# A Macaron layer on one core: unread products ahead of the in-block contraction, also in tiles 0 to 2

## The chip, the cores and the metric

The kernel runs on one core of a Trainium2 chip. The metric is the device time of one execution in microseconds. The time before is 759.36 us, the median of three runs (756.79 to 760.47).

## The reference

The input x holds 4 batches of 512 tokens of 128 features. It goes through three residual branches, each behind a layer norm:

```python
x = x + 0.5 * ffn(layernorm(x))       # 8 experts, top 2, 128 -> 512 -> 128, gelu
x = x + attn(layernorm(x))
x = x + 0.5 * ffn(layernorm(x))       # the same weights again
```

The middle branch is a recurrence over time. For each batch and each of 16 heads a state S of 2 x 16 numbers is turned by an angle and damped, and corrected by a key and a value:

```python
Sd   = stack([c*S0 + s*S1, -s*S0 + c*S1])
pred = einsum('bhsd,bhd->bhs', Sd, k)
Sn   = Sd + beta * (v - pred)[..., None] * k[:, :, None, :]
```

The results are read with queries, multiplied by gates, projected, group-normed over the whole sequence, gated again and projected to 128 features.

## The kernel before

The tokens are cut into four tiles of 128 time steps of all four batches (512 tokens each). The first feed-forward block works on tiles n = 0 to 3, the attention branch on tiles t = 0 to 3 one tile behind it, and the second feed-forward block on n = 4 to 7, one for each batch, after a group norm that needs all tiles. A feed-forward tile is 32 steps of `chunk(n, q)`: three float32r products of 512 columns (`up`, lines 1039 to 1041), a gelu on ScalarE (line 578), and eight matmul records for `down` three steps later (line 1084). DVE gathers the eight experts in `combine` (line 1633).

In the attention branch a tile is solved in blocks of four steps. For that it needs the dot products of keys with keys and of queries with keys inside a block. DVE forms them as element products in `att_bands(t, i)`, half i of the heads at a time: seven multiplications (line 1740), first three then four in the profile's groups. TensorE adds them up over a head's 16 features in `dots_of(s, i, t)`: four products of 32 columns of weights (line 1225), which the profile shows as eight records, into a bank of PSUM. ScalarE copies that bank out (`dots_out`, line 737), and `att_band` and `att_solve` on DVE use it. `att_bands(t, 1)` writes over the bands of half 0 and so waits for the first contraction. The scan itself (lines 1838 to 1841) is a long row of small DVE operations.

The order of the work is written out by hand for each engine, tile by tile, and each engine runs its own list in order; semaphores join them. TensorE's list puts jobs of the attention branch between chunks of the next feed-forward tile. Two banks (`m_ps`) serve all those jobs in turn, by a list `PLAN`. For half i of tile t the list of TensorE has: in tile 0 `dots_of(-1, 0, 0)` behind chunk 27 of n = 1 and `dots_of(-1, 1, 0)` behind chunk 30; in tile 1 behind chunk 30 of n = 2 and behind chunk 1 of n = 3; in tile 2 behind chunk 30 and behind chunk 34 of n = 3; in tile 3 among the scan's steps.

`stay_warm(signal, value, n, into)` waits for a semaphore and then issues n float32 products of the identity with 512 columns of constants (line 1071), whose result nobody reads; each is two matmul records. The kernel has them already at several places: while DVE scans (`warm_scan`, into `h_ps`), at the group norm, and at the contraction of tile 3, as `WARM_DOTS = [NT - 1]` says, into the contraction's own bank.

```python
def dots_of(s, i, t):
    o = job(f"dots{i}", s)
    if t in WARM_DOTS:
        k = 2 * NPAIR * WARM_DOTS.index(t) + 2 * i
        stay_warm(bands_begun, k + 1, 2, o)
        stay_warm(bands_begun, k + 2, 1, o)
    pe.wait_ge(bands_ready, NPAIR * t + i + 1)
    ...
# att_bands(t, i) on DVE, ahead of the seven multiplications and behind the fourth:
    if t in WARM_DOTS: dve.sem_inc(bands_begun, 1)
    ...
        if t in WARM_DOTS and (x_, o) == BANDS[3]: dve.sem_inc(bands_begun, 1)
```

Of the kernel before, what the change touches and what calls it, by code (L numbers as in the profile page):

```python
# [30 lines left out]
NT = L // P  # L31
# [42 lines left out]
NPAIR = 2  # L74
LAG = 3
STARTS_AT = 9
WARM_DOTS = [NT - 1]
LOGEXP, GELU, TRIG, SILU = "natural_log_exp_and_others", "gelu_and_others", "trig_and_small", "silu_and_others"

class Chain:  # L80
# [17 lines left out]
def macaron(nc, x, cols_d, rows_d, const_d, wr_d, w1_d, w2_d, b2_d, win_d, gw_d, qw_d, ro_d, ow_d, out):  # L98
    with ExitStack() as ctx:
# [237 lines left out]
        def job_full(eng, name, s):  # L337
            eng.wait_ge(m_full, PAT[s, name] + 1)
# [694 lines left out]
        def _(pe):  # L1033
# [34 lines left out]
            def stay_warm(signal, value, n=1, into=hps[0]):  # L1068
                pe.wait_ge(signal, value)
                for _ in range(n):  # L1070
                    nc.tensor.matmul(into[:], ident, const[:].rearrange("p i t -> p (i t)"), start=True, stop=True)  # L1071
# [17 lines left out]
            def job(name, s):  # L1089
                job_begin(pe, name, s)  # L1090
                return bank(name, s)
# [124 lines left out]
# [5 lines that stand above are left out]
# [340 lines left out]
        def _(dve):  # L1561
# [168 lines left out]
            def att_bands(t, i):  # L1730

                dve.wait_ge(turned_ready, 4 * (t + 1))
                if i > 0:
                    job_full(dve, f"dots{i - 1}", t - 1)
                if t in WARM_DOTS:
                    dve.sem_inc(bands_begun, 1)
                kk, qq = (T[:, 4 * i:4 * i + 4].rearrange("p g (n i) -> p g n i", i=BLK) for T in (kTt, qTt))
                for x_, o in BANDS:
# [3 lines left out]
                    if (x_, o) != BANDS[-1]:  # L1742
                        chm.add(ins)
                    if t in WARM_DOTS and (x_, o) == BANDS[3]:
                        dve.sem_inc(bands_begun, 1)
# [495 lines left out]
```

## Time and profile before

| | |
|---|---|
| three runs | 756.79, 759.36, 760.47 us |
| profiled execution | 759.25 us |
| its span, first to last instruction | 757.5 us |
| PE busy | 681.1 us, 90% |
| DVE busy | 458.6 us, 61% |
| ACT busy | 389.5 us, 51% |
| POOL busy | 85.4 us, 11% |
| mean granted TensorE clock | 0.955 of full |

All times are microseconds from the span's start, durations of groups too. PE is TensorE, DVE VectorE, ACT ScalarE, POOL GpSimd. "L1740" is a line of the kernel. A granted clock of 1.00 is 2.4 GHz, one of 0.50 is 1.2 GHz; a mean between them is a stretch that held both. In a timeline row the first number is the start, the second the time from the first start to the last end of the group, then engine, line, operation, written and read tiles, shapes and the number of records. A bracket at its end tells how long the engine idled before it and who released it. The bands lie in the tile `prod`.

### The profile page before, as it was taken

What the parts mean: (1) busy time and instruction counts of PE and PEld (TensorE: products, weight loads), DVE (VectorE), ACT (ScalarE), POOL (GpSimd) and SP (SyncE); (2) the same over time, 40 slices, a digit from 0 to 9 for tenths busy, and PEclk for the clock granted to TensorE, in tenths of its full rate; (3) what the DMA queues carried; (4) which work ended last, traced back from release to release, by engine and by line L of the source; (5) the groups of instructions that cost most, each with busy time, mean ns of one, the idle gap of its engine ahead of it and who ended that gap; (6) DMA issues with size and microseconds to landing.
All of it is one profiled execution on the core that took longest, in us unless ns stands there. A gap on an engine that the chain in (4) does not pass through costs nothing.

```text
span 757.5 us, 11233 instructions
## 1 busy us (share of the span) xinstructions
PE 681.1 (90%) x4022; PEld 544.7 (72%) x4022; DVE 458.6 (61%) x1631; ACT 389.5 (51%) x666; POOL 85.4 (11%) x113
## 2 busy tenths in 40 slices
PE   4999999999999999979793586967999999999997
PEld 3899669877688776877452443234899899999897
DVE  4313226589899898978988998863342434434311
ACT  2544557966569854785654530011543543543542
POOL 2246101210011310020400300001010000000000
PEclk9999899999999999999897698977999999999999
DMA  6120010000000001000000010001000200200000
GB/s 202 57 71 1 1 42 15 1 0 15 29 15 1 1 1 39 5 0 1 1 29 1 17 39 1 0 0 43 1 1 1 56 1 1 56 1 1 15 1 15
DMA packets 17766, 14.76 MB, mean 19 GB/s; under 512 B 1384, under 2 KB 14384, under 8 KB 17712
## 3 DMA queue, kind: packets, MB, share of 16 engines
q1 hardware_dynamic: 17712, 14.05, 6.4%
q8 instruction: 32, 0.52, 0.3%
q14 instruction: 22, 0.18, 0.1%
HBM read 9.86 MB, written 4.19 MB: 19 GB/s over the span
## 4 chain that ended last, share of the span: by engine, by line
PE 38%; DVE 18%; issue 2%; ACT 1%; POOL 1%; DVEq 0%; POOLq 0%; ACTq 0%
PE y_ps L1084 17%; PE h_ps L1039 5%; PE h_ps L1041 4%; PE h_ps L1040 4%; DVE pr L1838 2%; DVE pr L1840 2%; DVE X L1841 2%; DVE cb L1839 2%; DVE prod L1740 1%; PE m_ps L1234 1%; PE m_ps L1132 1%; PE m_ps L1253 1%; DVE qT L1856 1%; PE m_ps L1123 1%; DVE rL L1858 1%
## 5 line engine op out<-in xcount | busy, mean ns | idle before, releaser
L1084 PEld LDWEIGHTS y_ps<-w,hb 128*128 128x128 f32 x2048 | 265.1, 192 | 29.5 <-ACT hb L578 9.4
L1084 PE MATMUL y_ps<-w,hb 128*128 128x128 f32 x2048 | 268.6, 276 | 6.3 <-ACT hb L578 6.2
L578 ACT ACTIVATE hb<-h_ps,cols 128x512 f32<-128x512 f32 x256 | 170.1, 688 | 157.3 <-PE h_ps L1041 156.6
L1039 PE MATMUL h_ps<-xh,w1h 128*128 128x512 f32 x256 | 125.7, 491 | 0.0
L1633 DVE SCALAR_TENSOR_TENSOR acc<-y_ps,comb,acc 128x128 f32<-128x128 f32 x240 | 67.4, 344 | 85.1 <-PE y_ps L1084 84.2
L1040 PE MATMUL h_ps<-xh,w1l 128*128 128x512 f32 x256 | 102.4, 400 | 0.0
L1041 PE MATMUL h_ps<-xl,w1h 128*128 128x512 f32 x256 | 102.3, 400 | 0.0
L547 ACT ACT_TABLE_LOAD x57 | 73.1, 1283 | 1.8 <-PEq L2233 0.8
L1071 PE MATMUL h_ps<-const 128*128 128x512 f32 x82 | 46.9, 695 | 14.1 <-DVE X L1841 10.6
L1041 PEld LDWEIGHTS h_ps<-xl,w1h 128*128 128x128 f32 x256 | 49.3, 192 | 11.8
L1039 PEld LDWEIGHTS h_ps<-xh,w1h 128*128 128x128 f32 x256 | 50.1, 196 | 5.3 <-ACT hb L578 1.7
L1040 PEld LDWEIGHTS h_ps<-xh,w1l 128*128 128x128 f32 x256 | 50.0, 196 | 2.4 <-issue 1.0
L1071 PEld LDWEIGHTS h_ps<-const 128*128 128x128 f32 x82 | 15.3, 212 | 43.0 <-DVE X L1841 27.9
L1838 DVE TENSOR_TENSOR pr<-X,G 128x68 f32<-128x68 f32 x128 | 37.5, 293 | 5.3
L1626 DVE TENSOR_TENSOR acc<-xin,m_ps 128x512 f32<-128x512 f32 x8 | 5.5, 688 | 53.9 <-PE m_ps L1065 53.6
L1840 DVE TENSOR_TENSOR pr<-X,cb 128x80 f32<-128x80 f32 x128 | 33.2, 260 | 4.4
L1841 DVE TENSOR_REDUCE X<-pr 128x16 f32<-128x80 f32 x128 | 30.5, 238 | 4.4
L1839 DVE TENSOR_REDUCE cb<-pr 128x4 f32<-128x68 f32 x128 | 28.7, 224 | 4.4
L1132 PE MATMUL m_ps<-xg,cw 128*128 128x512 f32 x64 | 28.9, 603 | 0.0
L618 ACT ACTIVATE xnT<-X 128x256 f32<-128x256 f32 x8 | 5.4, 674 | 44.5 <-DVEq L1845 44.5
L411 POOL TENSOR_SCALAR rstd<-mv 128x4 f32<-128x4 f32 x12 | 3.2, 266 | 189.6 <-DVE mv L1581 189.6
L411 POOL TENSOR_SCALAR grs<-gvr 128x2 f32<-128x2 f32 x4 | 0.9, 230 | 201.5 <-DVE gvr L1911 201.5
(308 smaller groups left out, 900.1 us busy)
## 6 DMA issues: line engine op xcount, KB each, us to landing
w1s<-in_w SPq DMA_DIRECT2D x8, 256.0 KB, 3.2
gated<-zt SPq DMA_DIRECT2D x4, 512.0 KB, 3.7
gk<-gated SPq DMA_DIRECT2D x4, 512.0 KB, 4.6
xin<-in_x SPq DMA_DIRECT2D x4, 256.0 KB, 2.8
residual<-rs SPq DMA_DIRECT2D x4, 256.0 KB, 2.3
rs<-residual SPq DMA_DIRECT2D x4, 256.0 KB, 4.8
out_x<-xr SPq DMA_DIRECT2D x4, 256.0 KB, 2.4
win<-in_win SPq DMA_DIRECT2D x1, 400.0 KB, 3.3
```

The source lines that it names most:

```text
L547: nc.scalar.preload_act_table_set(name)
L578: nc.scalar.activation(hb[:, q % HBUF, :], hbank(n, q)[:], ACT.Gelu, bias=col("b1", q)).then_inc(gelu_done, 1)
L1039: nc.tensor.matmul(o, wh_, xh_, start=True, stop=False)
L1040: nc.tensor.matmul(o, wl_, xh_, start=False, stop=False)
L1041: return nc.tensor.matmul(o, wh_, xl_, start=False, stop=True)
L1071: nc.tensor.matmul(into[:], ident, const[:].rearrange("p i t -> p (i t)"), start=True, stop=True)
L1084: ins = nc.tensor.matmul(yps[e % YBANKS][:, b * D:(b + 1) * D], hb[:, q % HBUF, b * P:(b + 1) * P], w2[:, e, hc, :], start=(hc == 0 and b ...
L1633: ins = V.scalar_tensor_tensor(dst[:, b, :], yps[e % YBANKS][:, b * D:(b + 1) * D], comb[:, b, e:e + 1], acc[:, b, :], ALU.mult, ALU.add)
L1838: ch.link(V.tensor_tensor(pr1[:], X[:, n, :, BLK].unsqueeze(1).broadcast_to([P, BLK, W1E]), G[:, n], ALU.mult))
L1839: ch.link(V.tensor_reduce(cb[:, n, 0:BLK], pr1[:], AX, ALU.add))
L1840: ch.link(V.tensor_tensor(pr2[:], X[:, n, 0:HD, :], cb[:, n, :].unsqueeze(1).broadcast_to([P, HD, BLK + 1]), ALU.mult))
L1841: ins = V.tensor_reduce(X[:, (n + 1) % NB, 0:HD, BLK], pr2[:], AX, ALU.add)
```

## The change

The list of tiles whose contraction gets unread products ahead of it grows from the last tile to all four:

```diff
-WARM_DOTS = [NT - 1]
+WARM_DOTS = list(range(NT))
```

Through it `dots_of` issues for tiles 0 to 2 too, ahead of each contraction and in the bank that the contraction then overwrites, two products of 512 columns after the first event of `bands_begun` and one after the second; and `att_bands` makes these events for these tiles. The index of a tile in the list moves the numbers of the four events that tile 3 waits for from 1-4 to 13-16; their meaning stays. The orders on all engines are as they were.

## Rows read from the trace of the kernel before

**Rows 1.** Page, 40 slices of the span: PE's clock in tenths

```profile
PEclk9999899999999999999897698977999999999999
```

**Rows 2.** Windows: stretch, length, busy time of PE, PEld, DVE, ACT, POOL; clock

```profile
100.00:160.00 60.00, 59.87 (x395) 50.15 (x393) 34.31 (x126) 45.96 (x84) 7.04 (x5) 1.00 0.06 19
160.00:230.00 70.00, 67.96 (x394) 53.83 (x393) 63.27 (x219) 42.88 (x81) 7.15 (x10) 1.00 0.05 16
230.00:300.00 70.00, 68.15 (x408) 52.40 (x409) 62.88 (x226) 51.19 (x91) 11.32 (x10) 1.00 0.03 9
300.00:358.00 58.00, 52.02 (x340) 44.82 (x340) 49.54 (x176) 41.17 (x73) 3.87 (x2) 0.97 0.02 6
```

**Rows 3.** Chain that ended last, 330 to 375 us: start, time, what

```profile
349.95 1.88 PE m_ps L1225 x8
...
351.96 0.27 DVE prod L1740
```

**Rows 4.** Timeline of PE, 359 to 363 us: four unread products and what follows

```profile
359.23 3.70 PE L1071 MATMUL h_ps<-const 128*128 128x512 f32 x8
362.76 0.27 PE L1428 MATMUL m_ps<-const,rL 128*128 128x128 f32 x1
```

**Rows 5.** Timeline of PE: the six contractions of tiles 0 to 2

```profile
146.57 1.92 PE L1225 MATMUL m_ps<-prod,hsel 128*32 128x512 f32 x8
...
153.80 1.92 PE L1225 MATMUL m_ps<-prod,hsel 128*32 128x512 f32 x8
...
246.34 1.92 PE L1225 MATMUL m_ps<-prod,hsel 128*32 128x512 f32 x8
...
259.17 1.92 PE L1225 MATMUL m_ps<-prod,hsel 128*32 128x512 f32 x8
...
349.88 1.92 PE L1225 MATMUL m_ps<-prod,hsel 128*32 128x512 f32 x8
...
357.38 1.92 PE L1225 MATMUL m_ps<-prod,hsel 128*32 128x512 f32 x8
```

**Rows 6.** Timeline of DVE: the last four band products, tile 0 twice, tile 2

```profile
141.84 1.79 DVE L1740 TENSOR_TENSOR prod<-xc,w1s 128x512 f32<-128x512 f32 x4
...
151.29 1.80 DVE L1740 TENSOR_TENSOR prod<-xc,w1s 128x512 f32<-128x512 f32 x4
...
353.08 1.81 DVE L1740 TENSOR_TENSOR prod<-xc,w1s 128x512 f32<-128x512 f32 x4
```

**Rows 7.** Timeline of DVE: the split of n = 2, the copy of `retT`, bands of tile 2

```profile
157.14 0.43 DVE L1596 CAST xh<-xT 128x512 fp32r<-128x512 f32 x1 [1.96 <-PE h_ps L1041]
...
270.14 0.28 DVE L1880 COPY retT<-m_ps 128x128 f32<-128x128 f32 x1
...
351.96 1.20 DVE L1740 TENSOR_TENSOR prod<-w1s 128x384 f32<-128x384 f32 x3 [0.84 <-PE m_ps L1225]
```

**Rows 8.** Timeline of PE: the router's product, the transposition for `retT`, a stall

```profile
252.75 0.24 PE L1039 MATMUL m_ps<-wrh,xh 128*128 128x8 f32 x1 [0.52 <-DVE xl L1598]
...
268.96 0.30 PE L1379 MATMUL m_ps<-const,ret 128*128 128x128 f32 x1 [0.29 <-ACT X L604]
...
328.08 2.08 PE L1084 MATMUL y_ps<-w,hb 128*128 128x128 f32 x8 [3.81 <-ACT hb L578]
```

**Rows 9.** Timeline of ACT: the doubling of xk in tile 2

```profile
366.73 1.06 ACT L741 ACTIVATE xk<-xk 128x1024 f32<-128x1024 f32 x1 [0.34 <-POOL xk L501]
```

**Rows 10.** Timeline of DVE: the seven band products of tile 3's second half

```profile
441.38 1.20 DVE L1740 TENSOR_TENSOR prod<-w1s 128x384 f32<-128x384 f32 x3 [0.28 <-issue]
...
442.49 1.78 DVE L1740 TENSOR_TENSOR prod<-xc,w1s 128x512 f32<-128x512 f32 x4
```

**Rows 11.** Windows around two stretches of lower clock, columns as in rows 2

```profile
327.00:332.00 5.00, 3.92 (x17) 3.74 (x18) 4.42 (x20) 4.94 (x13) 0.00 (x0) 0.66 0.00 0
371.00:381.00 10.00, 7.77 (x14) 3.61 (x15) 9.17 (x22) 4.75 (x9) 0.00 (x0) 0.66 0.00 0
```

## The prediction

> **What bounds the kernel now.** I read the page's slices first, then busy time by stage, then the chain, then the six places that the change touches. In the slices the clock of PE is full up to about 360 us but for one slice near 80 us [rows 1]. By stage: from 100 to 160 us PE is busy for 59.87 of 60 us, while DVE has 34.31; from 160 to 300 us PE idles 2.04 + 1.85 us in 140 us and DVE is at 90%; from 300 to 358 us PE idles 5.98 us [rows 2]. So tile 0's attention is bound by PE, and in tiles 1 and 2 PE and DVE are both nearly full, with little slack on either. The chain that ended last reaches back only to 300 us; in it stands the first contraction of tile 2, with the band products of DVE right behind it [rows 3]. What bounds 140 to 300 us has to be read from who waits for whom.
>
> **The change part by part.** In `dots_of` of tiles 0 to 2 each of the two contractions gets three unread products ahead of it: two once DVE begins the bands of that half, one once four of its seven band products are out. That is 6 places, A to F in order of time, and 18 products. On DVE there are 2 more increments per half, 12 in all.
>
> Price of a product: ahead of the scan of tile 2 four of the same form run back to back at full clock, from 359.23 us to the transposition behind them at 362.76 us: 3.53 / 4 = 0.88 us each [rows 4], so 2.65 us for three.
>
> Is it hidden? Only if PE waits for the bands. It doesn't, at any of the six. At A the bands end at 141.84 + 1.79 = 143.63 us and PE begins the contraction at 146.57; at B 153.09 against 153.80; at F 354.89 against 357.38 [rows 5, 6]. B is the tightest of the six. The bands of the second half wait for the first contraction, so B's move later too, but by no more than PE does, and PE stays behind them. All three signals are thus up when PE arrives, and the products are plain work in PE's queue. Behind each stand the contraction, then all later work of PE; ScalarE's copy-out of the dots (and every gelu behind it in its order), DVE's second half of bands, the lanes.
>
> A and B (tile 0): 2.65 + 2.65 = 5.3 us. DVE's `ffn_split` stands at 157.14 us after 1.96 us of idle, released by PE's `up` products, which are queued behind B [rows 7]; from there DVE runs almost without a gap to 229 us [rows 2]. PE and DVE both move by 5.3 and nothing gives it back.
>
> C (tile 1): 2.65 us less 0.52: PE later idled 0.52 us at the router's product, waiting for DVE's split [rows 8]; as the split is itself held by an `up` product behind C, but for less than C adds, that wait closes. 2.1 us.
>
> D (tile 1): 2.65 us, and C's 2.1 before it, make PE 4.8 us late. What takes it over is DVE's copy of `retT` at 270.14 us [rows 7]; PE's transposition for it ended at 268.96 + 0.30 = 269.26, so DVE had 0.88 us to spare [rows 8]. DVE becomes 4.8 - 0.9 = 3.9 us late. From there to 328 us DVE leads: PE stalls at 328.08 for 3.81 us, on a gelu that ScalarE holds back until DVE's rates are there [rows 8]. PE's surplus of 0.9 us drowns in that stall. So C and D give 3.9 us together, D 1.8.
>
> E (tile 2): 2.65 us. DVE already waits 0.84 us for this contraction [rows 7], and the chain runs through it [rows 3]: nothing covers it.
>
> F (tile 2): PE goes on to four products, the transposition and the turns of gk without a gap [rows 4], ScalarE follows PE, and its doubling of xk, on which PE waits next, had stood 0.34 us for POOL [rows 9]. 2.65 - 0.34 = 2.3 us. Bounds: 0, if DVE and POOL lead here, and 2.65. I take 2.3, as the row of the doubling is the nearest one.
>
> DVE's increments: tile 3 has them already, and its seven band products take 442.49 + 1.78 - 441.38 = 2.89 us [rows 10], those of tile 2 without them 354.89 - 351.96 = 2.93 us [rows 6, 7]. No cost.
>
> Clock: the products run where the clock is full, so they can raise nothing at A to E. Two half-speed stretches lie near: 5 us at a mean of 0.66 hold 5 x 0.34 / 0.5 = 3.4 us at 1.2 GHz, around 330 us, right after the stall of 3.81 us, and 10 us at 0.66 hold 6.8 us, around 376 us [rows 8, 11]. At most half of that, 1.7 + 3.4 = 5.1 us, could be won, and one more stretch like the smaller would lose 1.7. I take zero: the first stall is shortened by 0.9 us of 3.81 only, and F's products end some ten microseconds before the second stretch, behind them the same four products as before.
>
> Sum: 5.3 + 3.9 + 2.65 + 2.3 = 14.2 us. The profiled execution took 759.25 us (span 757.5 and 1.75 around it), next to the median of 759.36; so 759.25 + 14.2 = 773.4 us. Its own range: 11.9 (F free) to 15.9 (nothing absorbed), 771.1 to 775.2 us.
>
> The Trainium skill, "TensorE: Matmul & The Clock Gate", section "Why this matters for your kernels", advises against idle gaps between bursts of products, since the clock then drops; by it alone filler work pays. The rows have full clock at each stage that holds A to E [rows 2], but for the stretch after the stall, which lies between D and E. What that rule could give at most is the first rival.
>
> **The rivals.** (1) The clock pays back: the products, or the shifted times, keep both half-speed stretches at 2.4 GHz. For: both lie on or next to the chain and follow stalls of PE. Against: no product is put into either stall. 773.4 - 5.1 = 768.3 us; with F hidden too, 766.0.
>
> (2) Dearer: no absorption, and one more half-speed stretch of 3.4 us somewhere on the chain: 759.25 + 15.9 + 1.7 = 776.9 us. For: PE and DVE are tight on each other, and stretches fall differently in each execution. Against: the small waits of rows 8 and 9 are real.
>
> (3) Not slower: PE's delay comes back in PE's own idle time, since DVE and ScalarE don't follow it. The place is the hand-over at 157.14 and 270.14 us: if DVE could run on there, PE would have its idle of 160 to 358 us, 2.04 + 1.85 + 5.98 = 9.9 us [rows 2], to catch up, and with rival 1's clock the cost is 15.9 - 9.9 - 5.1 = 0.9 us: 760.2 us. It decides from the point where DVE no longer waits for PE at these two places. Against: DVE's wait of 1.96 us is on PE, and the 0.88 us of slack is less than one place adds [rows 7, 8].
>
> That the products might wait on wrong events is excluded by the code: tile t uses events 4t + 1 to 4t + 4, and DVE makes four for each tile; tile 3 keeps its own four under higher numbers.
>
> **How the numbers follow.** Forecast 773.4 us, chance 0.61; rival 1 0.15; rival 2 0.17; rival 3 0.07. Of rival 3 I put 0.02 at faster by over 0.5% and 0.05 within. Half a per cent is 3.8 us, about what a measurement of this kernel can tell from no change (its three times lie 3.7 us apart). Slower by over 0.5%: 0.61 + 0.15 + 0.17 = 0.93. The range reaches from just under rival 1 with F hidden to just over rival 2: 765.5 to 777.5 us.
>
> **What would show it.** The chain or PE's timeline after: at each of A to F six records of L1071 into m_ps, back to back over some 2.65 us, the contraction right behind; tile 0's split on DVE at about 162.4 us; the `retT` copy at about 279.3 us; PE's stall near 337 us shortened to about 3 us; tile 2's first contraction at about 361.7 us; everything from 380 us on moved by 14.2. Wrong, if PE waits between the second and third product (then bands were late and part is hidden), if DVE's times move by less than PE's at 157 us, or if the two half-speed stretches are gone or have company.

## The result, and the profile after

The changed kernel takes 773.97 us in the median (773.38 to 777.19, four runs), the kernel before 759.60 beside it: a ratio of 1.0216 (95% interval 1.0185 to 1.0248). It is slower. The profiled execution took 774.1 us, 14.85 more than that of before; its span is 772.3. The page's slices, which answer to [rows 1]:

```profile
PEclk9999899999999999999999598987999999999999
```

Up to 360 us the clock's picture is as before. Behind it the slices stand at 9 up to 425 us, where before had 8, 9 and 7: a stretch at half speed near 376 us of before is half as long here, and a long one that began near 407 us begins near 422 (0.66 over 405 to 410 us before, over 420 to 425 us here), later by as much as the rest. The changed kernel's timeline of PE has, ahead of each of the contractions of [rows 5], six records of L1071 (two for each of the three products) without a gap between them, and the contraction right behind:

```profile
148.10 2.74 PE L1071 MATMUL m_ps<-const 128*128 128x512 f32 x6
150.77 1.92 PE L1225 MATMUL m_ps<-prod,hsel 128*32 128x512 f32 x8
...
157.90 2.74 PE L1071 MATMUL m_ps<-const 128*128 128x512 f32 x6
160.57 1.92 PE L1225 MATMUL m_ps<-prod,hsel 128*32 128x512 f32 x8
...
253.02 2.74 PE L1071 MATMUL m_ps<-const 128*128 128x512 f32 x6
...
268.20 2.74 PE L1071 MATMUL m_ps<-const 128*128 128x512 f32 x6
...
338.43 1.16 PE L1084 MATMUL y_ps<-w,hb 128*128 128x128 f32 x8 [3.52 <-ACT hb L578]
...
360.16 2.74 PE L1071 MATMUL m_ps<-const 128*128 128x512 f32 x6
362.83 1.92 PE L1225 MATMUL m_ps<-prod,hsel 128*32 128x512 f32 x8
...
370.23 2.74 PE L1071 MATMUL m_ps<-const 128*128 128x512 f32 x6
...
380.21 1.17 PE L1106 MATMUL m_ps<-const,gk 128*128 128x128 f32 x8 [1.21 <-DVE rT L1869]
```

No place has an idle time in brackets: no signal was late, so nothing of the products lies in a wait. The stall of 3.81 us [rows 8] is still there with 3.52. The last line has a wait that before did not have, of which more below. To read by how much the work moved, I compare the start of the same DVE instruction in both traces and call such an instruction a mark. DVE's timeline of the same execution, with the marks of [rows 7] and two more:

```profile
146.66 0.23 DVE L1761 TENSOR_SCALAR turns<-m_ps 128x64 int32<-128x64 f32 x1 [1.42 <-PE m_ps L1195]
...
163.92 0.43 DVE L1596 CAST xh<-xT 128x512 fp32r<-128x512 f32 x1 [5.96 <-PE h_ps L1041]
...
280.99 0.29 DVE L1880 COPY retT<-m_ps 128x128 f32<-128x128 f32 x1 [0.61 <-PE m_ps L1379]
...
365.04 1.19 DVE L1740 TENSOR_TENSOR prod<-w1s 128x384 f32<-128x384 f32 x3 [3.56 <-PE m_ps L1225]
...
417.11 0.23 DVE L1661 TENSOR_SCALAR n<-n 128x128 f32<-128x128 f32 x1
```

and the rows of the kernel before, on DVE, for the marks that were not shown:

```profile
145.03 0.23 DVE L1761 TENSOR_SCALAR turns<-m_ps 128x64 int32<-128x64 f32 x1 [1.41 <-PE m_ps L1195]
...
399.75 2.29 DVE L1660 TENSOR_REDUCE n<-prod 128x128 f32<-128x2048 f32 x1 [0.22 <-ACT prod L677]
402.07 0.23 DVE L1661 TENSOR_SCALAR n<-n 128x128 f32<-128x128 f32 x1
```

Read as shifts against before: 1.63 us already at 146.66, ahead of the first product; 6.78 at the split (163.92 - 157.14), so tile 0 gave 5.15; 10.85 at `retT` (280.99 - 270.14), so tile 1 had added 4.07; 10.36 ahead of E; 13.08 at tile 2's second bands, so E gave 2.72; 15.04 at 417.11, so F gave 1.96. At the end of the span it is 14.8 (772.3 - 757.5). (Tile 1 in the end gave 10.36 - 6.78 = 3.58.) The three tiles give 5.15 + 3.58 + 4.68 = 13.4 us. The chain that ended last, which answers to [rows 3], now holds E and F, with a small product of DVE that was not in it:

```profile
360.32 2.58 PE m_ps L1071 x6
362.90 1.88 PE m_ps L1225 x8
...
370.39 2.58 PE m_ps L1071 x6
372.97 1.88 PE m_ps L1225 x8
...
377.90 1.94 DVE dots L1818
```

The first 1.63 us are no part of the change: they are there before its first product, and in the experiments the same mark stands anywhere from 1.7 us earlier to 1.5 later. Two things that no edit touches make up these differences. The start: DVE's split at 67.70 us of before comes 1.4 to 3.4 us later in every other trace. And the clock: over 80 to 90 us it is 0.66 in before and 0.68 or 0.69 in the changed kernel, x3, x4, x9 and x10, but 1.00 in x1, x2, x5, x6, x7 and x8, and these six come 3.1 us earlier across that stretch.

### The profile page after: what moved, and what is told of

Same layout as the page of the kernel before. It is cut to its first block, busy times and chain, and to the rows that moved or that the text cites. A ratio compares the mean times of both kernels' runs of the same rounds, so it can differ in the third digit from the quotient of the medians.

```text
span 772.3 us, 11315 instructions
## 1 busy us (share of the span) xinstructions
PE 694.6 (90%) x4058; PEld 549.9 (71%) x4058; DVE 458.6 (59%) x1631; ACT 389.2 (50%) x666; POOL 82.0 (11%) x113
## 4 chain that ended last, share of the span: by engine, by line
PE 47%; DVE 18%; ACT 3%; issue 2%; POOL 0%; DVEq 0%; ACTq 0%
PE y_ps L1084 19%; PE h_ps L1039 5%; PE h_ps L1041 5%; PE h_ps L1040 5%; DVE pr L1838 2%; DVE pr L1840 2%; DVE X L1841 2%; PE m_ps L1132 2%; DVE cb L1839 2%; PE m_ps L1071 1%; PE m_ps L1123 1%; PE m_ps L1106 1%; PE m_ps L1234 1%; PE m_ps L1253 1%; PE m_ps L1225 1%
## 5 line engine op out<-in xcount | busy, mean ns | idle before, releaser
L1071 PE MATMUL h_ps<-const 128*128 128x512 f32 x82 | 47.0, 697 | 14.2 <-DVE X L1841 10.8
L1071 PEld LDWEIGHTS h_ps<-const 128*128 128x128 f32 x82 | 15.4, 212 | 43.1 <-DVE X L1841 27.8
L1132 PEld LDWEIGHTS m_ps<-xg,cw 128*128 128x128 f32 x64 | 12.2, 194 | 15.8 <-issue 15.8
```

The lines of the kernel that those rows point to most:

```text
L1132: ins = nc.tensor.matmul(o[:].rearrange("p (b t) -> p b t", b=B), cw[:, c * KS + j], xg[:, c, :, j:j + P], start=(j == 0), stop=(j == KS - 1))
```

## The experiments

Each differs from the kernel before by the edit shown. Shifts are those of DVE's marks against the trace of before, with the shift at the mark ahead of the edit taken off.

**Each tile alone.** The edit of x1; x2 has `[1, NT - 1]` there, x3 `[2, NT - 1]`:

```
-WARM_DOTS = [NT - 1]
+WARM_DOTS = [0, NT - 1]
```

> Unread products at tile 0 (A, B) and, as before, tile 3. Theory (the products are work in PE's queue, 0.88 us each, less what later waits give back): 6 x 0.88 = 5.3 us, nothing given back, 1.007 of before. Rival 'hand-over' (DVE and ScalarE don't follow PE, PE's idle time takes it up): under 1 us. Rival 'clock': the same 5.3 us less up to 5.1 if both later half-speed stretches go.

Measured: 763.32 us, ratio 1.0068 (1.0046 to 1.0089). Tile 0's split on DVE:

```profile
162.62 0.43 DVE L1596 CAST xh<-xT 128x512 fp32r<-128x512 f32 x1 [5.95 <-PE h_ps L1041]
```

5.48 us later than before, of which 0.33 stood ahead of the products: 5.15 again, DVE waiting on PE all the while. The hand-over rival, by which DVE would run on there, falls at this line.

> Unread products at tile 1 (C, D) and tile 3. Theory: 5.3 less 0.52 (router's product) less 0.88 (slack at the retT copy) = 3.9 us, 1.005 of before; in the trace DVE's times at 300 us move by 3.9 and PE's stall behind gelu is 0.9 us shorter. Rival 'hand-over': PE's stall of 3.8 us takes up nearly all, under 1 us. Without any absorption: 5.3 us.

Measured: 762.70 us, 1.0044 (1.0022 to 1.0066). By the marks tile 1 gives 4.1 us at `retT` and 3.56 at 300 us:

```profile
272.53 0.29 DVE L1880 COPY retT<-m_ps 128x128 f32<-128x128 f32 x1 [0.62 <-PE m_ps L1379]
...
302.44 0.69 DVE L1667 TENSOR_TENSOR rs<-rs,m_ps 128x512 f32<-128x512 f32 x1
```

(shifts 2.39 and 1.85, with -1.70 ahead of the first product). Some 0.5 us come back between the two.

> Unread products at tile 2 (E, F) and tile 3. Theory: 2.65 at E and 2.3 at F, 5.0 us, 1.0065 of before; if F is hidden behind POOL and DVE 2.65 us. With tile 0 and tile 1 alone it should add up to the whole change, 14.2 us. Rival 'clock': the half-speed stretch near 376 us goes and 3.4 us come back, 1.6 us.

Measured: 762.56 us, 1.0062 (1.0038 to 1.0086). The mark at 402.07 moves to 408.09, by 6.02 with 1.44 ahead: 4.58 us. The three ratios add up to 0.0068 + 0.0044 + 0.0062 = 0.0174, times 759.4 = 13.2 us, beside 13.4 by the marks of the changed kernel. Each ratio is known to some 0.0022 only; by the marks the three give 5.15 + 3.56 + 4.58 = 13.3. The tiles add, and none pays for another.

**Twice and a third as many products.** Six at each place in x4, whose edit is shown, and one in x8, with 1 and 0 in place of 4 and 2; `WARM_DOTS` is `list(range(NT))` in both:

```
-                    stay_warm(bands_begun, k + 1, 2, o)
-                    stay_warm(bands_begun, k + 2, 1, o)
+                    stay_warm(bands_begun, k + 1, 2 if t == NT - 1 else 4, o)
+                    stay_warm(bands_begun, k + 2, 1 if t == NT - 1 else 2, o)
```

> All four tiles, at the six places of tiles 0 to 2 twice the products (four and two in place of two and one). Theory (price by the product, fixed slack): 6 x 5.3 - 1.74 = 30.1 us over before, 1.040. Rival 'price by the place' (the extra waits, the switch to other weights and back, not the streaming): as with the single dose, about 14 us, 1.019. Proportional with no fixed slack: 28.8 us, twice the measured 14.4.

Measured: 787.31 us, 1.0379 (1.0348 to 1.0410). By the marks 10.29 us in tile 0, 8.70 in tile 1, 8.88 in tile 2, 27.9 in all. On PE, place A:

```profile
147.96 5.32 PE L1071 MATMUL m_ps<-const 128*128 128x512 f32 x12
```

Tile 0 gives 10.29 / 12 = 0.858 us for one product, as 5.15 / 6 did. In tile 1 the second dose costs 8.70 - 3.56 = 5.14 = 6 x 0.857, all of it, so what tile 1 swallows does not grow with the dose: 6 x 0.858 - 3.56 = 1.6 us. In tile 2 E gives 5.29, again the whole second dose over 2.72, but F 3.59 beside 1.96: only 1.63 of its second 2.57. A price for the place, whatever is in it, falls.

> All four tiles, at the six places of tiles 0 to 2 one product in place of three. Theory with the price of 0.858 us that the doubled dose showed and the slacks as forecast (0.5, 0.9 and 0.3 us, each used up by one product or less): A, B and E 0.86 each, C 0.34, D 0.3, F 0.5, together 3.8 us, 1.005 of before. Rival 'proportional to the dose': 14.4 / 3 = 4.8 us. Rival 'price by the place': 14 us.

Measured: 761.95 us, 1.0044 (1.0021 to 1.0067). Tile 0 gives 1.72 us = 2 x 0.86; tile 1 only 0.30 of its 1.72, as the slack takes 1.42 of it; tile 2 1.37, of which E 1.01 and F 0.36. A cost in proportion (3.56 / 3 = 1.2 in tile 1) falls. Between 325 and 345 us, where it has no product, the clock was lower in this execution (0.83, before 0.91), and the marks moved by 1.03 us across it; that is left out of these figures.

**The same product in a real stall.** PE stands still for 3.8 us ahead of 328 us [rows 8]. In x5 four products fill most of that; x6 adds the two lines at the end of the edit, which put three into waits around 370 us:

```
-            for q in range(17, 21):
+            for q in range(17, 20):
                 chunk(3, q)
+            up(3, 20)
+            wait_freed(pe, "turn_q0", 1)
+            stay_warm(FREE["turnx"], 1, 4, bank("logs", 1))
+            down(3, 17)
...
             lanes_of(2, "xm", xk, xk_ready, 6)
+            stay_warm(xk_ready, 6, 2)
             xnorm(2)
+            stay_warm(xr_ready, B * 4, 1)
```

> The kernel before, with four unread products put into one real stall of PE: where it waits 3.8 us for a gelu of n = 3 near 328 us, into the bank of the job that comes next. Theory (filler costs nothing where PE idles, and helps where the clock would fall): the products are hidden but for about 0.1 us, the half-speed stretch of 3.4 us behind the stall goes, at most 1.7 us less, about -1.5 us on the chain. Rival 'clock falls anyway': within 0.3 us of before. Rival 'filler always costs its stream': +3.4 us.

Measured: 755.72 us, 0.9964 (0.9947 to 0.9981): faster than both kernels. Its timeline of PE, and its window, which answers to the first of [rows 11]:

```profile
324.37 3.59 PE L1071 MATMUL m_ps<-const 128*128 128x512 f32 x8
...
328.35 1.16 PE L1084 MATMUL y_ps<-w,hb 128*128 128x128 f32 x8 [0.38 <-ACT hb L578]
```

```profile
327.00:332.00 5.00, 4.62 (x29) 3.57 (x28) 4.32 (x21) 4.96 (x11) 0.00 (x0) 1.00 0.00 0
```

The stall of 3.81 is 0.38 us: the products end that much ahead of the gelu, which comes when it came before (328.35 against 328.08, with 0.28 of start). The clock behind them is 1.00 instead of 0.66; over 325 to 345 us it is 1.00 in x6 and x10 too, which hold the same products, and 0.91 in before. DVE's next wait on PE shrinks by it: the mark of 338.17 us comes 1.60 us earlier, close to the 3.4 / 2 = 1.7 that full clock can save there.

> As the run with the first stall filled, and three more products in the gaps ahead of and behind the transposition of xr in tile 2 (near 372 us), where the second half-speed stretch lies. Theory: both stretches go, -1.5 and up to -3.4 us, about -4 us together. Rival 'clock falls anyway': the three products cost about 1 us where their gaps of 1.89 and 0.78 us are too short at half speed, so 0 to +1 us.

Measured: 755.78 us, 0.9962 (0.9947 to 0.9978), no better than x5. The window that answers to the second of [rows 11]:

```profile
371.00:381.00 10.00, 9.23 (x22) 3.75 (x22) 8.86 (x31) 4.24 (x7) 0.00 (x0) 1.00 0.00 0
```

The low clock is gone there too, yet from 338 to 402 us x6 gains 0.51 us and x5, which keeps half of it (0.83 in this window), 0.56. DVE shows why: in the row of 399.75 us of before it waits 0.22 us for that chain, and for its copy of `retT` ahead of it 0.48. PE can come earlier by more than these, and DVE then leads.

**None at all**, tile 3's products taken away too:

```
-WARM_DOTS = [NT - 1]
+WARM_DOTS = []
```

> The kernel before with no unread products at any contraction, tile 3 included. At tile 3 DVE's bands end 1.9 us before PE begins the first contraction and at the same time as PE the second. Theory (queue work): the first three products of tile 3 cost PE 1.9 us, but DVE isn't waiting for them there, and the second three are hidden; 0 to -1 us, plus whatever the clock does. Rival 'they keep the clock': without them half-speed reaches further into 433 to 450 us, +1 to +3 us.

Measured: 759.11 us, 1.0014 (0.9997 to 1.0032), no difference that can be told from none. In tile 3 PE waits for the bands, and without the products its contractions show it:

```profile
434.13 1.92 PE L1225 MATMUL m_ps<-prod,hsel 128*32 128x512 f32 x8 [0.94 <-DVE prod L1740]
...
444.06 3.58 PE L1225 MATMUL m_ps<-prod,hsel 128*32 128x512 f32 x8 [2.56 <-DVE prod L1740]
```

The second, behind a wait of 2.56 us, runs at half speed (3.58 instead of 1.92): over 440 to 450 us the clock is 0.83 instead of 1.00, as the rival of this run said, and PE's next work comes 0.7 us later. By 506 us that is gone, but not by anything tile 3 does: sixteen records of L1234 at 502 us took 2.02 us in this execution and 3.64 in that of before, and 2.02 in x1, x3 and x5 too, which have tile 3's products. So what the products keep where the cover is real is about 0.7 us in the trace; whether it reaches the end isn't shown, as the interval holds anything from nothing to 2.4 us.

**F alone**, as its cost was the least understood:

```
-WARM_DOTS = [NT - 1]
+WARM_DOTS = [2, NT - 1]
...
-                    stay_warm(bands_begun, k + 1, 2, o)
-                    stay_warm(bands_begun, k + 2, 1, o)
+                    stay_warm(bands_begun, k + 1, 0 if (t, i) == (2, 0) else 2, o)
+                    stay_warm(bands_begun, k + 2, 0 if (t, i) == (2, 0) else 1, o)
```

> Three products at F alone (second contraction of tile 2), none at A to E. Theory of the prediction: F costs its 2.58 us less the 0.34 us that the doubling of xk had stood for POOL, 2.2 us: 759.2 + 2.2 = 761.4 us, ratio 1.003; PE's transposition for rT moves by 2.58, and DVE's copy of rT behind it by as much. Rival, POOL in the way: in the changed kernel POOL's 1.93 us on xk stood just ahead of DVE's copy of rT, and F's cost came from there; with E gone DVE and POOL aren't moved, so POOL's xk (364.70 us before) begins only behind DVE's last product on dots (362.64), that product keeps its 0.21 us, and the path through DVE moves by 2.6 at most. If POOL made F dear, F alone is cheaper than with E. Free (0, the lower bound), if DVE and ScalarE lead here: ratio 1.000.

Measured: 762.26 us, 1.0043 (1.0019 to 1.0066). By the marks, with 3.16 us ahead of F: `rT` is copied 6.74 us later, so 3.58 from F, and the mark of 399.75 us moves by 5.06, so 1.90 in the end. The rival of this run, that DVE's product on dots keeps its 0.21 us once E is gone, fell. DVE's timeline of this kernel, and the start of POOL's record beside it:

```profile
366.20 0.28 DVE L1808 TENSOR_TENSOR dn<-mL 128x96 f32<-128x96 f32 x1 [2.10 <-ACT mL L586]
...
368.00 1.83 DVE L1818 TENSOR_TENSOR dots<-xn,dn 128x32 f32<-128x32 f32 x1
369.88 0.29 DVE L1869 COPY rT<-m_ps 128x128 f32<-128x128 f32 x1
...
371.66 1.11 DVE L1655 TENSOR_SCALAR xa<-acc,mv,rstd 128x128 f32<-128x128 f32 x4
```

```profile
367.79 1.98 POOL L501 TENSOR_TENSOR xk<-kv,tail 128x1024 f32<-128x1024 f32 x1 [0.24 <-POOL rms L414]
```

What it did in the kernel before, on DVE and on POOL:

```profile
362.64 0.21 DVE L1818 TENSOR_TENSOR dots<-xn,dn 128x32 f32<-128x32 f32 x1
...
364.93 2.61 DVE L1655 TENSOR_SCALAR xa<-acc,mv,rstd 128x128 f32<-128x128 f32 x4
```

```profile
364.70 1.99 POOL L501 TENSOR_TENSOR xk<-kv,tail 128x1024 f32<-128x1024 f32 x1 [0.24 <-POOL rms L414]
```

F holds back the dots, so ScalarE's copy-out of them and its copy to `mL` right behind in its queue; DVE waits 2.10 us for that copy and reaches L1818 just when POOL has begun on xk, by 0.21 us here. The small product then ends with POOL's (368.00 + 1.83 = 369.83 against 367.79 + 1.98 = 369.77). Before, the same work of POOL held DVE's `xa` instead: 2.61 us there, 1.11 here. So 1.6 us are lost on the path to `rT`, and 1.5 given back a few instructions later.

**The products ahead of tile 2's scan taken away**, on top of x5; their waits stay:

```
+                n = 0 if s == 2 else 1
                 for k in range(4 if s == NT else NB - 4, NB - 1):
-                    stay_warm(scan_state, NB * (s - 1) + k + 1)
-                stay_warm(starts_ready, 2 * s)
+                    stay_warm(scan_state, NB * (s - 1) + k + 1, n)
+                stay_warm(starts_ready, 2 * s, n)
```

> The kernel before with four unread products moved into the stall of 3.8 us (as in the run that filled this stall alone, 755.7 us) and, further, without the four unread products ahead of the scan of tile 2 that the kernel before has; their waits stay. They hold PE from 359.23 to 362.76 us, 4 x 0.858 = 3.4 us. Theory: what a product costs is decided by who is late next. DVE reaches the copy of rT by its own order at 362.85 us and waited only 0.29 us for PE's transposition, so taking the products away gives back 0.3 us there, and up to 0.9 where PE's turns of xk waited on ScalarE: 755.0 to 755.5 us, ratio to the kernel before 0.995. Rival, a product costs its whole stream wherever PE doesn't wait: 755.7 - 3.4 = 752.3 us, ratio 0.991. Rival, they keep the clock: without them a further stretch at half speed appears near 365 us, worth 1.7 us or more: 757.4 us, ratio 0.998.

Measured: 756.98 us, 0.9971 (0.9952 to 0.9991), not to be told from x5's 0.9964. Its timeline of PE (the edit moves the lines: L1226 is L1225 of before, L1433 L1428, L1874 L1869), and a window:

```profile
357.22 1.92 PE L1226 MATMUL m_ps<-prod,hsel 128*32 128x512 f32 x8
360.90 0.30 PE L1433 MATMUL m_ps<-const,rL 128*128 128x128 f32 x1 [1.76 <-ACT cb L588]
361.90 0.71 PE L1106 MATMUL m_ps<-const,gk 128*128 128x128 f32 x4 [0.70 <-ACT gk L741]
363.05 2.63 PE L1106 MATMUL m_ps<-const,gk 128*128 128x128 f32 x12 [0.43 <-DVE rT L1874]
```

```profile
360.00:370.00 10.00, 7.19 (x38) 5.94 (x39) 9.40 (x33) 7.27 (x13) 7.56 (x8) 0.83 0.01 2
```

Of the 3.4 us of PE 2.9 turn into waits for ScalarE and DVE (1.76 + 0.70 + 0.43); `rT` is copied 0.27 us earlier, as its wait of 0.29 said, and at 402 us the gain over before is 2.0 us beside x5's 2.2 (each with its own start taken off). "Its whole stream" (ratio 0.991, or 0.993 with 1.7 us of clock on top) lies outside the interval, and so, by a little, does the forecast 0.995. The rival of the clock came about in part: 0.83 in this window, 1.00 in before and in x5, so 3.4 us at half speed. Behind it PE waits 0.52 us for ScalarE's xk, 0.96 in x5, which takes up most of that. The four products thus cost nothing that could be measured, ten microseconds behind place E, where three cost 2.7; whether they also gain something by the clock (0.998 lies inside the interval) stays open.

## Why the prediction was right, and where it wasn't

**The cover.** That PE doesn't wait for the bands at any of the six places held: no idle time within or behind any of the groups of three. Each product held PE in full, and doubling them (x4) added in full at A to E. At F it didn't, of which below.

**The price** was mis-sized by a little: 0.88 us from [rows 4] took in the hand-over to the transposition; doubled and single runs give 0.858. A place costs 2.57 us, not 2.65.

**A and B**, 5.3 forecast: 5.15 in the changed kernel, 5.15 alone, 10.29 doubled. Right, but for the price.

**C and D**, 3.9 forecast: 4.07 at `retT`, 3.56 to 3.58 further on. That slack is taken once is right: single and double dose lose the same 1.6 us, one product alone 1.4. But the sum is near by two errors that partly cancel. Up to `retT` the two slacks of [rows 7, 8] gave 5.15 - 4.07 = 1.08 us, not 0.52 + 0.88 = 1.40. PE made up 0.71 at the router's product but lost 0.46 again shortly behind it, where its wait for ScalarE (L597) grew from 0.48 to 0.94. And PE's surplus behind `retT` hardly went into the stall: it closed a wait of 0.79 us at 320.81 us, and the stall went from 3.81 to 3.52, not to about 3. The rest of the 1.6 lies behind `retT`, on POOL, and the step missed it. The changed kernel, DVE and then POOL:

```profile
281.20 2.25 DVE L1827 TENSOR_TENSOR prod<-G,dots 128x1632 f32<-128x1632 f32 x1
283.49 1.86 DVE L1829 TENSOR_TENSOR G<-G,prod 128x1632 f32<-128x1632 f32 x1
```

```profile
280.46 1.28 POOL L476 TENSOR_TENSOR rs<-acc,xa 128x512 f32<-128x512 f32 x1 [6.75 <-DVE xa L1655]
```

and the kernel before:

```profile
270.34 1.85 DVE L1827 TENSOR_TENSOR prod<-G,dots 128x1632 f32<-128x1632 f32 x1
272.22 2.83 DVE L1829 TENSOR_TENSOR G<-G,prod 128x1632 f32<-128x1632 f32 x1
```

```profile
270.30 3.03 POOL L476 TENSOR_TENSOR rs<-acc,xa 128x512 f32<-128x512 f32 x1 [5.30 <-DVE xa L1655]
```

POOL's sum began 0.7 us ahead of DVE's two long products instead of with them, so that it was over sooner: they take 4.11 us together instead of 4.68, and some 0.5 us come back.

**E**, 2.65 forecast: 2.72, and by the difference of x3 and x9 4.58 - 1.90 = 2.68. Right. (Each dose gives the products' own time and 0.15: 1.01, 2.72 and 5.29.)

**F**, 2.3 forecast: 1.96, alone 1.90. The size is near, the way was wrong. The step took the doubling of xk, which had stood 0.34 us for POOL, as what gives back, and had PE lead. The chain of before shows DVE, POOL and then ScalarE there, with no product of PE among them:

```profile
364.70 2.00 POOL xk L501
366.73 1.06 ACT xk L741
```

What F does is hit DVE, by way of ScalarE's copy to `mL`: that comes 2.44 us later, 0.27 of it slack. DVE then loses 1.7 us to POOL at L1818 (1.93 instead of 0.21), and 0.29 that it had waited for PE close. That is 3.6 us at `rT`, and PE, which the step had going on without a gap, stands 1.21 us for it. Of these 3.6 us 1.7 come back by 400 us: 1.2 up to the end of DVE's long products (`xa` unhindered 1.5, some of it spent on a wait for ScalarE and on POOL again), and 0.5 as the waits of 0.48 and 0.22 close. Bounds of 0 and 2.65 for F would not have held at `rT`, and that the end came near 2.3 is luck: one, three and six products gave 0.36, 1.96 and 3.59, by no fixed slack. With one (x8) DVE reaches L1818 1.7 us ahead of POOL's product, with six (x4) behind its end, and in both L1818 takes its 0.21.

**DVE's increments**, nothing forecast: nothing seen. Tile 2's seven bands of the second half take as long as before.

**The clock**, zero forecast with bounds of 5.1 won and 1.7 lost. Of the two low stretches the first is unchanged in length; the second is half as long in the changed kernel:

```profile
339.00:344.00 5.00, 5.00 (x27) 4.57 (x26) 4.30 (x19) 4.94 (x11) 0.00 (x0) 0.66 0.00 0
386.00:396.00 10.00, 7.34 (x21) 3.54 (x20) 9.24 (x20) 5.71 (x11) 0.00 (x0) 0.83 0.00 0
```

(10 us at 0.83 hold 3.4 us at 1.2 GHz, where [rows 11] hold 6.8.) The step's "if the stretches are gone" came half true without a gain to match: x6 shows that this one is worth some 0.5 us, not the 3.4 of the bound, since DVE is hardly behind PE there. Nor is it known that the products shortened it: in x1 and x5, which have none in tile 2, it was shorter as well (x1: 20 us at 0.91 from 376 us on, 3.6 us; x5: 10 us at 0.83 from 371 us on, 3.4 us).

The Trainium skill, "TensorE: Matmul & The Clock Gate", section "Why this matters for your kernels", advises against idle gaps between bursts. The runs agree where there is a gap (x5: 1.00 instead of 0.66, 1.6 us at the next hand-over), and they show that where PE has none the same product only costs its stream.

**The sum.** 14.2 forecast, 13.4 by the marks of the changed kernel, 13.2 by the three tiles' ratios. The medians differ by 14.4 and the profiled executions by 14.85, of which 1.6 is the start. So the nearness of the profiled 774.1 to 773.4 owes something to the start: by the terms alone 772.6 would have been due. For the other executions no trace tells. What lies between the terms and the measured times stays open: the ratio's interval is 14.1 to 18.8 us, just above the 13.4 of the marks, from four runs of each kernel that spread over 3.7 us and more.

**The rivals.** A clock that pays back needs a product in a real stall, which x5 shows and this change doesn't have. Not slower: shut out by x1. Dearer: its longer stretch at half speed came about in single executions of x1, x8 and x9 (0.83 over 325 to 345 us), at a place where they have no product; it is not what the change does, and the trace of the changed kernel does not have it.

## What to carry to other kernels

An unread product at full clock is plain work: it holds PE for its 0.858 us wherever PE is not waiting. In tiles 0 and 1 and at E the price was lowered only by slack that is there already, once, whatever the dose; at F and ahead of tile 2's scan, where DVE, POOL and ScalarE led, part or all of it was lost on the way. Before putting filler in, look for the idle time in PE's own row. Here no place without a bracket gained; a bracket of 3.8 us with low clock behind it gave 0.36% when it was filled. What a delay of PE costs at the end is then read one hand-over further, from who else is late: the wait in front of DVE's and ScalarE's rows, and what POOL is doing just then.

## What had not been expected of the hardware

DVE and POOL shut each other out for about a whole instruction. DVE's product of 128x32, 0.21 us by itself, took 1.83 to 1.93 us when it began while POOL's product of 128x1024 ran, and ended within 0.1 us of it; a product of 128x1632 took 2.83 us instead of 1.86 beside POOL's sum of 128x512, which itself took 3.03 instead of 1.28. The Trainium skill, "SBUF — State Buffer", section "Who interferes with whom", has the two engines contend for one pair of ports by an exclusive lock that the first to come holds. These rows agree; only at 270.3 us, where the two starts lie 0.04 us apart, it is DVE that runs unhindered though POOL's record starts first. A shift of 2 us may so put a small instruction of the path behind a long one of POOL, or free it.

The low stretch behind the stall near 330 us isn't of one length. In x9, whose first product stands behind 360 us, so that PE does up to there what it does in the kernel before, it was about twice as long as in the trace of before (clock 0.83 from 325 to 345 us; before 0.91), and DVE's marks moved by another 1.6 us across it:

```profile
325.00:345.00 20.00, 16.16 (x94) 14.55 (x92) 14.80 (x54) 15.80 (x27) 3.87 (x2) 0.83 0.00 0
```

In x1, whose products stand in tile 0, it was as long, and the marks moved by 1.1 us. With the stretch of 80 to 90 us, which is there or not for 3.1 us, and the records at 502 us, which run at full or at half speed for some 1.6, a single trace can so carry more from the clock than three products cost at a place. None of this stands where an edit put a product; shifts have to be read across the edit, not over the whole span.
